# Four accumulation banks in place of two for the first direction's projected tiles

### What does this kernel compute?

```python
def gnn(input, heads, tails, rel, W_self, b_self, W_rel, b_rel):      # input = layernorm(x)
    h_self = input @ W_self.T + b_self
    H_all = einsum('rod,nd->rno', W_rel, input) + b_rel[:, None, :]   # 16 projections, 8 for each direction
    agg = segment_sum(H_all[rel, tails], heads, N) + segment_sum(H_all[rel + 8, heads], tails, N)
    return relu(h_self + agg)

x = x + gnn(layernorm(x), src, dst, edge_type_8, ...)
x = x + ffn(layernorm(x))          # each node takes one of 8 matrices, by the bin of its first value
```

### What was edited?

In the first direction (tiles 0 to 159) the projected tiles rotate over four banks: `bank0`, `bank1`, `bank5` and `bank6`. The last two are two of the three banks of the sums, which begin at slot 163; the first sum waits until all the first direction's tiles have been read. From tile 160 on the tiles rotate over `bank0` and `bank1`, as before. The bias of tile t + 4 is written where that of tile t + 2 was written, once tile t has been read; four biases are written at the start in place of two. Two more banks are set to zero by TensorE at the start.

```diff
--- before.py
+++ after.py
@@ -223,11 +223,20 @@
 
         bank = [ctx.enter_context(nc.psum_tensor(f"bank{i}", [P, D], F32)) for i in range(8)]
         pj = bank[0:2]
+        pj4 = bank[0:2] + bank[5:7]
         wt = bank[2]
         pm = bank[3]
         sm = bank[4]
         ag = bank[5:8]
         SM_START, SM_LAST, SM_TILE = 100, 100, 200
+
+        def tile_bank(t):
+
+            return pj4[t % 4] if t < TILES else pj[t % 2]
+
+        def tile_before(t):
+
+            return t - 4 if t < TILES + 2 else t - 2
 
         def paired(values, n, wide):
 
@@ -502,17 +511,18 @@
             def put_bias(t):
 
                 w = t // NT
-                act.wait_ge(proj_read, t + 1)
+                if tile_before(t) >= 0:
+                    act.wait_ge(proj_read, tile_before(t) + 3)
                 if t % NT == 0:
                     act.wait_ge(ld_bias[w % 2], 16 * (w // 2 + 1))
-                nc.scalar.activation(pj[t % 2][:, :], bias[:, w % 2, :], ACT.Copy,
+                nc.scalar.activation(tile_bank(t)[:, :], bias[:, w % 2, :], ACT.Copy,
                                      scale=ex[:, 11:12].bitcast(F32)).then_inc(bias_in, 1)
 
             def row_high(t):
                 u = t % STEPS
                 act.wait_ge(proj, t + 1)
                 act.wait_ge(row_out[u], 16 * (t // STEPS + 1))
-                nc.scalar.activation(trow[:, u, 0:D], pj[t % 2][:, :], ACT.Copy, scale=2.0 ** -14).then_inc(proj_hi, 1)
+                nc.scalar.activation(trow[:, u, 0:D], tile_bank(t)[:, :], ACT.Copy, scale=2.0 ** -14).then_inc(proj_hi, 1)
 
             def store_rows(t):
                 u = t % STEPS
@@ -531,7 +541,7 @@
                 last.then_inc(code_ready, 1)
 
             act.wait_ge(banks_set, 1)
-            for t in range(2):
+            for t in range(4):
                 put_bias(t)
             for t in range(2 * TILES):
                 row_high(t)
@@ -545,7 +555,10 @@
                 store_rows(t)
                 if t % NT == 4 and 1 <= t // NT:
                     load_bias(t // NT + 1)
-                put_bias(t + 2)
+                if t + 4 < TILES + 2:
+                    put_bias(t + 4)
+                elif t >= TILES:
+                    put_bias(t + 2)
             for t in range(2 * TILES, LAST_SLOT):
                 for blk, i in slot_groups(t + 1):
                     multiply_codes(blk, i)
@@ -621,8 +634,8 @@
 
 
             pe.wait_ge(yt_lo, NT + 2)
-            for slot in range(2):
-                mm = nc.tensor.matmul(pj[slot][:, :], zeros[:, 0:P], big[:, 0:D], start=True, stop=True)
+            for slot in range(4):
+                mm = nc.tensor.matmul(pj4[slot][:, :], zeros[:, 0:P], big[:, 0:D], start=True, stop=True)
             mm.then_inc(banks_set, 1)
 
 
@@ -646,7 +659,7 @@
                 if j == 0:
                     pe.wait_ge(wt_lo, DK * (w + 1) + 1)
                 pe.wait_ge(bias_in, t + 1)
-                ps = pj[t % 2][:, :]
+                ps = tile_bank(t)[:, :]
                 for k in range(DK):
                     yh, yl = yT[:, 0, k, j * P:(j + 1) * P], yT[:, 1, k, j * P:(j + 1) * P]
                     nc.tensor.matmul(ps, yh, wmov[:, w % 2, 0, k, :], start=False, stop=False, skip_group_check=True)
@@ -671,6 +684,8 @@
             def sum_entry(e):
                 blk = entry_block(e)
                 i = e - entry_base(blk)
+                if e == 0:
+                    pe.wait_ge(proj_read, TILES + 2)
                 if i == 0:
                     pe.wait_ge(oh_ready, e + 1)
                     pe.nop(nofuse=True)
@@ -1078,7 +1093,7 @@
             def row_low(t):
                 u = t % STEPS
                 dve.wait_ge(proj_hi, t + 1)
-                V.scalar_tensor_tensor(out=trow[:, u, D:2 * D], in0=pj[t % 2][:, :], scalar=2.0 ** -14,
+                V.scalar_tensor_tensor(out=trow[:, u, D:2 * D], in0=tile_bank(t)[:, :], scalar=2.0 ** -14,
                                        in1=trow[:, u, 0:D], op0=ALU.mult, op1=ALU.subtract).then_inc(proj_read, 1)
 
             def meetings(blk):
```

### What did one profiled run look like?

How to read it: one execution, slowest core, us unless ns; L and a number is a source line. 1 busy time by engine, 2 the same in 40 slices (tenths; PEclk the granted TensorE clock), 3 DMA queues, 4 the chain that set the end, 5 groups by cost and what they waited for, 6 DMA issues and landing times.

```text
span 2563.1 us, 43912 instructions
## 1 busy us (share of the span) xinstructions
PE 2077.2 (81%) x9498; PEld 948.8 (37%) x9499; DVE 1806.1 (70%) x4148; ACT 1010.0 (39%) x2131; POOL 1319.4 (51%) x1336
## 2 busy tenths in 40 slices
PE   3799989999989999999999999766766666665177
PEld 2344444444444444444444444222222222222143
DVE  6567878977777777777788868767777755455911
ACT  5545656545544544544444435223133201000422
POOL 1000000006766666666777757666675777776344
PEclk9999999999999999999999999988889878688589
DMA  9333222337778777777888857566665777776654
GB/s 343 110 115 108 104 97 103 107 111 243 239 225 247 235 220 243 222 226 229 263 267 249 259 171 201 168 180 181 185 191 152 233 220 230 221 233 196 225 170 139
DMA packets 213802, 503.87 MB, mean 197 GB/s; under 512 B 29382, under 2 KB 62150, under 8 KB 213571
## 3 DMA queue, kind: packets, MB, share of 16 engines
q0 software_dynamic: 106432, 348.09, 46.4%
q10 hardware_dynamic: 86256, 113.01, 12.5%
q1 hardware_dynamic: 20882, 40.08, 4.5%
HBM read 401.57 MB, written 101.71 MB: 196 GB/s over the span
## 4 chain that ended last, share of the span: by engine, by line
PE 54%; DVE 15%; POOL 12%; issue 8%; ACT 4%; DMA 4%; DVEq 1%; ACTq 1%; SPq 0%; POOLq 0%
PE bank L685 19%; POOL gath L406 11%; PE bank L652 9%; PE bank L654 9%; PE bank L653 9%; PE bank L666 6%; DVE acc L1075 3%; ACT mov L529 2%; DVE ohc L1042 2%; DVE trow L1081 2%; DMA gath<-ffn_rows,wstage 2%; DVE ohr L1039 1%; DMA gath<-table,gidx 1%; PE bank L635 1%; DVE gath L911 1%
## 5 line engine op out<-in xcount | busy, mean ns | idle before, releaser
L406 POOL DMA_INDIRECT gath<-table,gidx x1252 | 1231.0, 983 | 1064.1 <-DMA table<-trow 536.3
L685 PE MATMUL bank<-gath,oh 128*128 x3112 | 842.9, 409 | 211.9 <-SPq L344 117.7
L1075 DVE SCALAR_TENSOR_TENSOR acc<-bank,ex,acc 128x512 f32 x778 | 583.6, 750 | 307.4 <-PE bank L685 250.3
L685 PEld LDWEIGHTS bank<-gath,oh 128*128 128x128 f16 x3112 | 317.1, 102 | 672.3 <-issue 466.8
L652 PE MATMUL bank<-big 128*128 128x512 f16 x1360 | 519.2, 382 | 24.4 <-ACT bank L508 22.5
L654 PE MATMUL bank<-big 128*128 128x512 f16 x1360 | 518.4, 381 | 0.0
L653 PE MATMUL bank<-big 128*128 128x512 f16 x1360 | 518.3, 381 | 0.0
L529 ACT ACTIVATE mov<-ohc,big 128x156 f16<-128x156 f16 (+1 forms) x626 | 214.5, 414 | 321.4 <-DVE ohc L1042 321.3
L508 ACT ACTIVATE bank<-bias,ex 128x512 f32<-128x512 f32 x340 | 234.6, 690 | 258.3 <-DVE trow L1081 215.4
L515 ACT ACTIVATE trow<-bank 128x512 f16<-128x512 f32 x320 | 189.9, 593 | 304.9 <-PE bank L654 301.4
L666 PE MATMUL bank<-mov,ohr 128*128 128x312 f16 (+1 forms) x1252 | 230.4, 312 | 93.5 <-ACT mov L529 93.3
(11 more groups left out here) (207 smaller groups left out, 1253.9 us busy)
## 6 DMA issues: line engine op xcount, KB each, us to landing
table<-trow ACTq DMA_DIRECT2D x320, 256.0 KB, 2.3
gath<-table,gidx POOLq DMA_INDIRECT x1252, 3.9
big<-in_L_gnn_W_rel SPq DMA_DIRECT2D x16, 1024.0 KB, 7.4
wstage<-in_L_gnn_W_rel ACTq DMA_DIRECT2D x60, 256.0 KB, 3.0
big<-in_L_ffn_W ACTq DMA_DIRECT2D x8, 1024.0 KB, 5.5
ffn_rows<-acc SPq DMA_DIRECT2D x20, 256.0 KB, 2.0
ffn_rows<-trow SPq DMA_DIRECT2D x20, 256.0 KB, 2.0
gath<-in_x SPq DMA_DIRECT2D x19, 256.0 KB, 3.0
```

The source lines that it names most:

```text
L406: pool.indirect_dma_start(out=gath[:, v * 2 * D:(v + 1) * 2 * D], out_offset=None, in_=table[d].ap(), in_offset=bass.IndirectOffsetOnAxis( ...
L685: mm = nc.tensor.matmul(ps, oh[:, e % HOTS, v * P:(v + 1) * P], gath[:, bass.ds(rows_at + (2 * v + h) * D, D)], start=(v == 0 and h == 0), ...
L1075: V.scalar_tensor_tensor(out=tile, in0=ag[e % 3][:, :], scalar=agg_scale, in1=tile, op0=ALU.mult, op1=ALU.add).then_inc(agg_read, 1)
```

### How fast was the old version?

| | before |
|---|---|
| median of 3 runs | 2567.73 us (2565.11 to 2568.12) |
| the profiled execution's own time | 2564.95 us |
| its span | 2563.1 us |
| TensorE busy (matmul) | 2077.2 us, 81% |
| VectorE busy | 1806.1 us, 70% |
| ScalarE busy | 1010.0 us, 39% |
| GpSimd busy | 1319.4 us, 51% |
| mean granted clock of TensorE | 0.936 |

### What was expected?

TensorE was taken as nearly full, with GpSimd's gathers waiting for the first direction's last row. Gains of 2, 2.5, 5, 1.5 and 1 us made 12, less some 2 lost: 2567.7 - 10 = 2557.7, predicted 2558 us, range 2550 to 2566.

### Did it help?

Change in run time: -0.48%.

With four banks in the first direction the kernel takes 2551.64 us (median of 6 runs, 2548.9 to 2554.95) against 2563.91 us before (median of 6 runs in all, 2560.85 to 2568.12). The ratio is 0.9952, with a 95% interval of 0.9939 to 0.9965: 12.3 us less, with 9 to 16 us inside the interval. The profiled execution took 2551.86 us, its span is 2550.1 us.

The account below looks back on a forecast made before the run.

Parts of the forecast that it names:

- the five stretches: First direction: up to 240 us, 240 to 340, around 350, the rest up to 545, and the last 38 us.
- In the ranking stretch the loop of ScalarE and VectorE, not the banks, sets the pace.: From 240 to 340 us: the store, bias and next-tile read set the pace; of 6.5 us of waits 2.5 are won.
- Of 6.6 us of waits at a burst of VectorE's work around 350 us, 5 are won.: Around 350 us: the waits come from a single burst of VectorE work with slack behind it; 5 of 6.6 us won.
- 2 us won up to 240 us, and 1.5 us of the rest up to 545 us.: First direction: 2 of 2.3 us of waits won up to 240 us, 1.5 of some 4 us later up to 545.
- 1 us won in the last stretch, and 2 us lost again, as the last row still hangs on the loop.: Last 38 us: 1 of 2.5 us won; some 2 us lost, as last row and first gather hang on the loop.
- The strongest way to the other side, 2570 us: Loop binds over the whole ranking, TensorE's lead is gone when sums begin, ScalarE copies slightly later; slower by over 0.2%: 0.05.

Follow-up runs that it names:

- the kernel with reading ahead: Kernel with four banks, but in the first direction ScalarE reads the high half of tile t + 1 before storing tile t: 2535.47 us, ratio 0.9898.
- the kernel with later code products: Kernel with four banks, but in the first direction TensorE takes each group of code products one slot later: 2544.89 us, ratio 0.9933.

### Why was the prediction right, and where its terms were not?

The forecast was 10 us faster, 2558 us, by taking TensorE's 22.5 us of waits for the bias and asking in each stretch how much could be kept. Measured were 12.3 us (interval 9 to 16). Direction and size held. The terms did not: the five stretches were put at 2, 2.5, 5, 1.5 and, at the end, -1 us, and measured 4.0, 0.0, 2.3, 3.3 and 6.0 us, with 2.2 us lost again by a later start in this trace. That the sum came near is luck, as these errors cancelled. The time itself, 2551.6 us, lies 6.4 us below the forecast; 3.8 of them are in the starting point, 2567.7 us as the median of three runs and 2563.9 as that of six.

**The main cause of the measured gain** is that TensorE no longer stops when VectorE's uneven work makes it late in freeing a bank. Each tile gets a bias in its accumulation bank before it is projected, and the bias waits until VectorE has read the tile before in that bank. The waits for the bias fell from 22.5 us in 26 times to none; 14.1 us came back as waits for the code products. As gathers start only when the last row of the direction is stored, and everything behind that store takes the same 1980 us in both kernels, the first gather's 12.7 us became the span's 13.0 us. The largest piece, 6.0 us, lies in the last eight tiles; with four banks for tiles 148 to 159 alone 5.6 us of it were there and the kernel took 2557.45 against 2562.35 us (ratio 0.9985, 0.9975 to 0.9994). Up to 1.7 of the 6.0 us are a lower clock behind TensorE's stop, which one other trace with two banks at that place does not have. For the pieces of 4.0 us up to tile 52 and 3.3 us from tile 124 to 152 no single burst was looked for.

**In the ranking stretch the loop of ScalarE and VectorE, not the banks, sets the pace.** Right, and shown. ScalarE stored tile t, behind VectorE's low half, before it copied tile t + 1. With two, three or four banks, tiles 52 to 84, the stretch in which VectorE ranks the edges, take 103 to 104 us. With four banks and ScalarE's copy of the next tile put ahead of that store they take 97.5 us, TensorE is busy for all of the stretch, and the kernel takes 2535.47 us. So TensorE's own work for two tiles is 6.1 us on average there (97.5 / 16), where I had added up 5.85 us from 24 matmuls and one code product; the loop's is 6.5 us (103.8 / 16). But having named the loop, I still counted 2.5 us of gain there. That term was mis-sized: it measured 0.0.

**Of 6.6 us of waits at a burst of VectorE's work around 350 us, 5 are won.** Mis-sized: 2.3 us, of which 1.0 us is also there in traces of kernels that kept two banks at this place. Two code products behind the burst stopped TensorE for 2.6 and 2.8 us, as they tied it to VectorE two tiles behind, and its matmuls behind both stops stood 0.43 us apart. I had written of this tie and not charged it here. With those products one slot later the same place gave 2.0 us more, and the next 32 tiles 2.4 us more.

**2 us won up to 240 us, and 1.5 us of the rest up to 545 us.** Both measured about twice that, 4.0 us up to tile 52 and 3.3 us at tiles 124 to 152. I took the idle column as the whole of the waiting. A matmul lasts 0.38 us in the records while the next starts after 0.215 us, so each wait is longer by 0.165 us than its row says, and shorter ones don't show at all. Up to 240 us that makes 2.3 + 4 x 0.165 = 3.0 us out of the four waits shown, and a delay that doesn't show can add up to 0.165 us: an estimate that leaves room for the 4.0 us and doesn't prove them. From 88 to 582 us weight loads and matmuls of the projection's first line waited 89 times for the bias in the kernel before, the matmuls alone 26 times:

```profile
  ACT bank L508: 69.5, 89
```

**1 us won in the last stretch, and 2 us lost again, as the last row still hangs on the loop.** This step failed, by 7 us and in sign. In the last eight tiles the stored row hung on the projection, not on the loop: VectorE waited 3.82 us for tile 153, since TensorE had stopped for 2.12 us and then ran for 3 us at the lower of its two clocks. In another kernel with two banks at this place, where the clock stayed up, VectorE still waited 2.25 us. With tiles projected ahead VectorE caught up: the last eight tiles took 2.35 us each in place of 3.1 us. That stretch of the kernel before had a granted clock of 0.96, and I had read it as an idle time of 2.5 us only.

The page "TensorE: Matmul & The Clock Gate" of the Trainium skill, section "Wait — 56ns, not 53.3ns?", gives start-to-start times of 426.7 and 215.7 ns for 512 columns at the two clocks; the trace agrees, with 0.43 us behind the stop and 0.215 us ahead of it.

**The strongest way to the other side, 2570 us: the loop binds over the whole ranking and the lead is gone at the end.** It did not come. The loop binds in the ranking stretch, but the end does not depend on the lead kept from there: four banks from tile 148 on were enough for the gain of the last eight tiles.

**Three banks in place of four** took 2545.82 against 2562.19 us, a ratio of 0.9945 beside 0.9952 for four. The fourth bank's worth can't be measured.

### What carries over to other kernels?

In this case more buffers between engines helped where the consumer is late by bursts and has slack behind them; over the stretch in which it is late on average, 32 tiles took 103.8 us with two banks and with four. Compare that period with the producer's own work before counting a gain, and look for an order of instructions that ties two consumers together (here a store that waits for one engine ahead of a copy that the other waits for): undoing it, on top of four banks, gave about 14 us where the banks had given 12. And at the last item of a stage count the path, not the producer's idle time: there the producer's delay, and a lower clock after the stop where it comes, goes straight into the result.

### What did the runs show of the hardware?

A stop of TensorE of 2.12 us was followed, about 1 us after it resumed, by matmuls 0.43 us apart for 3 us, with a granted clock of 0.52 from 558 to 560 us, at a place where it had been fully busy before. By the spacings that cost 1.7 us, nearly as much as the stop itself, and I had not counted it. But the same stop does not always bring it: with four banks up to tile 75 and two behind it, a stop of 2.13 us at the same tile was followed by matmuls 0.215 us apart and a granted clock of 1.00. In the traces of this case, from 350 to 361 us, stops of 2.6 to 4.3 us were each followed by the lower clock; at 347.5 us a stop of 1.74 us in the kernel with reading ahead was not, and at 549.8 us one of 1.78 us in the kernel with later code products was. What decides it these runs don't show. And the first projection's matmuls stood 0.43 us apart, until 90.2 us in the kernel before and 93.6 us in the kernel after, while the profile's granted clock reads 1.00: there only the spacing shows it.
